# An attention and mixture-of-experts layer on one core: routing weights turned by VectorE in blocks of 32 by 32

### What does this kernel compute?

```python
# x: 2 batches of 512 tokens, 256 wide; 32 experts of width 96, 8 of them for a token
x = x + layernorm(attention(layernorm(x)))
z = layernorm(x)                                    # per token
router_logits = z @ gate_w.T                        # (1024, 32)
probs = softmax(router_logits)
top_w, top_i = top_k(probs, 8)
top_w = top_w / top_w.sum(-1, keepdims=True)
comb = zeros(1024, 32); comb[t, top_i] = top_w      # routing weights
g = einsum("th,ehi->eti", z, gate_proj)
u = einsum("th,ehi->eti", z, up_proj)
o = einsum("eti,eih->eth", silu(g) * u, down_proj)
y = einsum("eth,te->th", o, comb)
x = x + layernorm(y)
```

### What does the change do?

The logits' stationary operand is taken with a stride: tile `t` of the logits holds tokens `4i + t` and no longer tokens `128t + i`. The routing weights then have token `4i + t` on partition `i`. VectorE's transpose turns each block of 32 partitions by 32 experts, and writes with a stride of 4 elements, so that partition `32q + e` holds the weights of expert `e` for the 128 tokens `128q` to `128q + 127`. One store of 128 rows of 512 bytes puts them in the DRAM tensor, whose layout is as before. The identity products, ScalarE's copies and the waits for them go.

```diff
-        combT = sb("combT", [EXPERTS, BATCHES, TOKENS])
+        comb_turned = sb("comb_turned", [P, BATCHES, P])
...
+            def store(b):
+                sp.dma_start(comb_rows[b].rearrange("e (q f) -> q e f", q=4),
+                             comb_turned[:, b, :]).then_inc(comb_stored, 16)
...
             for b in range(BATCHES):
-                sp.wait_ge(combT_ready, b + 1)
-                sp.dma_start(comb_rows[b], combT[:, b, :]).then_inc(comb_stored, 16)
+                sp.wait_ge(turned_ready, b + 1)
+                store(b)
                 sp.wait_ge(comb_stored, 16 * (b + 1))
...
                         mm = product(bank(BANK_LOGITS[b])[:, 2 * t * EXPERTS:2 * (t + 1) * EXPERTS],
-                                     z[:, b, k, t * P:(t + 1) * P], gw[:, k, :], n == 0, n == 2 * KD - 1)
+                                     z[:, b, k, :].rearrange("p (i t) -> p t i", t=TILES)[:, t], gw[:, k, :],
+                                     n == 0, n == 2 * KD - 1)
                 mm.then_inc(logits_psum, 1)
-            def turn_weights(b):
-                pe.wait_ge(comb_ready, b + 1)
-                for t in range(TILES):
-                    mm = nc.tensor.transpose(bank(BANK_COMB)[0:EXPERTS, t * P:(t + 1) * P], comb[:, b, t, :], ident)
-                mm.then_inc(combT_psum, 1)
...
             def turn_back(b):
-                pe.wait_ge(combT_ready, BATCHES)
...
             gate(0, 1, 1)
-            turn_weights(0)
             pe.wait_ge(shifted_ready, 1)
             up(0, 1, 1)
-            projection(1, range(2))
-            pe.wait_ge(combT_ready, 1)
-            projection(1, range(2, TILES))
+            projection(1, range(TILES))
...
-            turn_weights(1)
             for s in range(CHUNKS - 4, CHUNKS):
...
-            def weights_turned(b):
-                act.wait_ge(combT_psum, b + 1)
-                nc.scalar.copy(combT[:, b, :], bank(BANK_COMB)[0:EXPERTS, :]).then_inc(combT_ready, 1)
...
             split_gu(2, 0, 2)
-            weights_turned(0)
             silu(0, 0)
...
-                step(s % 2, s, (s + 2) % CHUNKS, (s + 1) % CHUNKS,
-                     (lambda: weights_turned(1)) if s == CHUNKS - 4 else None)
+                step(s % 2, s, (s + 2) % CHUNKS, (s + 1) % CHUNKS)
...
                 nc.vector.tensor_tensor(comb[:, b], chosen[:, b],
                                         rsum[:, b, :].unsqueeze(2).to_broadcast([P, TILES, EXPERTS]),
                                         ALU.mult).then_inc(comb_ready, 1)
+                dve.wait_ge(comb_ready, b + 1)
+                nc.vector.transpose(comb_turned[:, b, :].rearrange("p (i t) -> p t i", t=TILES),
+                                    comb[:, b]).then_inc(turned_ready, 1)
```

More of the change, by code:

```diff
@@ L153, in attention_moe_kernel @@
         BANK_LOGITS = (3, 7)
-        BANK_COMB = 6
         BANK_TURNED_Y = 4
@@ L242, in attention_moe_kernel @@
         comb_ready = sem("comb_ready")
-        combT_psum = sem("combT_psum")
-        combT_ready = sem("combT_ready")
+        turned_ready = sem("turned_ready")
         comb_stored = sem("comb_stored")
```

### Where does the old version spend its time?

One profiled execution on the slowest core, in us unless ns is written; L12 is line 12 of the kernel. 1 busy time (PEld: TensorE's weight loads), 2 busy tenths in 40 slices (PEclk: granted clock), 3 DMA queues, 4 the chain that ended last, 5 costly groups with the idle time before them and its releaser, 6 DMA issues.

```text
span 255.4 us, 3821 instructions
## 1 busy us (share of the span) xinstructions
PE 246.7 (97%) x1168; PEld 201.9 (79%) x1168; DVE 172.6 (68%) x341; ACT 137.9 (54%) x272; POOL 126.2 (49%) x113
## 2 busy tenths in 40 slices
PE   7999999999999999999999999999999999999991
PEld 2688889886888888878888888888888888888880
DVE  3768658378798767586656658976666566666645
ACT  3568681825665564585555445555555554545432
POOL 1422311227657555446565537656574756556512
PEclk9999999999999999999999999999999999999997
DMA  6999910164000000000004700110000000000002
GB/s 206 350 429 422 423 71 3 37 193 108 0 3 1 0 0 3 0 0 0 1 3 126 205 8 3 42 42 0 0 0 0 0 0 0 0 0 0 0 3 82
DMA packets 7709, 17.64 MB, mean 69 GB/s; under 512 B 1488, under 2 KB 4688, under 8 KB 6928
## 3 DMA queue, kind: packets, MB, share of 16 engines
q1 hardware_dynamic: 7424, 17.22, 19.2%
q10 hardware_dynamic: 272, 0.26, 0.3%
HBM read 16.29 MB, written 1.18 MB: 68 GB/s over the span
## 4 chain that ended last, share of the span: by engine, by line
PE 84%; DVE 7%; ACT 3%; DMA 2%; issue 1%; POOLq 0%; DVEq 0%; POOL 0%; SPq 0%; ACTq 0%
PE psum L408 49%; PE psum L397 32%; DVE split L1128 2%; PE psum L423 2%; DMA w_att<-in_w_qkvo 2%; ACT split L803 1%; PE psum L590 1%; DVE stats L949 1%; DVE y_sb L1030 1%; DVE glu L1138 1%; DVE glu L1134 1%; DVE glu L1152 1%; ACT L787 1%; POOLq L54 0%; PE psum L531 0%
## 5 line engine op out<-in xcount | busy, mean ns | idle before, releaser
L341 POOL TENSOR_TENSOR guL<-w_raw,guH 128x512 fp32r<-128x512 f32 x48 | 64.1, 1336 | 81.9 <-ACT guH L770 81.9
L408 PE MATMUL psum<-zH,guH 128*128 128x512 f32 x192 | 75.5, 393 | 0.0
L408 PE MATMUL psum<-zH,guL 128*128 128x512 f32 x192 | 74.8, 389 | 0.0
L397 PE MATMUL psum<-split 128*128 128x512 f32 x270 | 69.3, 391 | 0.8 <-DVE split L1128 0.8
L1128 DVE TENSOR_TENSOR split<-glu,split 128x512 fp32r<-128x512 f32 x48 | 49.5, 1032 | 28.0 <-ACT split L803 27.9
L345 POOL TENSOR_TENSOR split<-w_raw,split 128x256 fp32r<-128x256 f32 x47 | 50.4, 1072 | 21.0 <-ACT split L775 21.0
L397 PEld LDWEIGHTS psum<-split 128*128 128x128 f32 x270 | 50.2, 188 | 12.5 <-DVE split L1128 1.7
L408 PE MATMUL psum<-zL,guH 128*128 128x512 f32 x192 | 59.2, 389 | 0.0
L803 ACT CAST split<-glu 128x512 fp32r<-128x512 f32 x48 | 29.8, 622 | 32.0 <-DVE glu L1138 23.9
L770 ACT CAST guH<-w_raw 128x512 fp32r<-128x512 f32 (+1 forms) x48 | 29.8, 622 | 24.8 <-PE psum L408 24.8
L797 ACT ACTIVATE glu<-psum 128x512 f32<-128x512 f32 x48 | 28.6, 597 | 27.1 <-PE psum L408 18.4
(11 more groups left out here) (115 smaller groups left out, 196.3 us busy)
## 6 DMA issues: line engine op xcount, KB each, us to landing
w_raw<-in_ffn_w SPq DMA_DIRECT2D x6, 1536.0 KB, 16.4
turned<-comb_rows SPq DMA_DIRECT2D x12, 128.0 KB, 3.0
kv<-comb_rows SPq DMA_DIRECT2D x12, 128.0 KB, 3.1
w_att<-in_w_qkvo SPq DMA_DIRECT2D x4, 256.0 KB, 4.8
out<-att SPq DMA_DIRECT2D x8, 128.0 KB, 1.8
x_sb<-in_x SPq DMA_DIRECT2D x3, 256.0 KB, 5.0
turned<-comb_rows SPq DMA_DIRECT2D x8, 64.0 KB, 2.0
kv<-comb_rows SPq DMA_DIRECT2D x8, 64.0 KB, 2.1
```

The costliest lines, as they stand in the source:

```text
L341: nc.gpsimd.tensor_tensor(guL[:, j, :], w_raw[:, c, 0:GU], guH[:, j, :], ALU.subtract).then_inc(guL_ready, 1)
L397: return nc.tensor.matmul(dst, lhs, rhs, start=start, stop=stop)
L408: mm = nc.tensor.matmul(dst, a, right[second], start=start and n == 0, stop=stop and n == last)
```

### What were the times without the change?

| | |
|---|---|
| median of 3 runs | 257.92 us (257.8 to 257.98) |
| the profiled execution: its time | 257.43 us |
| its span, first to last instruction | 255.4 us |
| granted TensorE clock, mean | 0.993 |
| TensorE matmuls busy | 246.7 us, 97% |
| TensorE weight loads busy (overlap the matmuls) | 201.9 us, 79% |
| VectorE busy | 172.6 us, 68% |
| ScalarE busy | 137.9 us, 54% |
| GpSimd busy | 126.2 us, 49% |
| share of TensorE in the chain that ended last | 84% |
| DMA | 17.64 MB in 7709 packets, 1488 of them under 512 B |

### Did it help?

Change in run time: +2.4%.

The changed kernel took 263.92 us (median of 4 runs, 263.16 to 264.4) against 257.86 us (257.54 to 257.98) for the kernel before: a ratio of 1.0237, 95% interval 1.0217 to 1.0257. It is 6.1 us slower, where 0.8 us faster was forecast.

What follows compares the result with a forecast made beforehand. TensorE was taken to bound the kernel at both places where the change acts. 257.92 us less 0.9 for the identity products gave 257.0; 0.1 for small losses made it 257.1 us, range 256.5 to 258.9.

Steps and rivals of the forecast that it cites:

- The four identity products of each batch leave TensorE's path: On TensorE's chain of waits in both batches: removing the products on the routing weights saves 0.44 + 0.44, about 0.9 us.
- VectorE's new transpose: One added per batch, 0.3 to 0.5 us; VectorE idle in the first, should fit a 0.58 us gap in the second.
- The store of 512-byte rows and ScalarE's copies lie off the path: Store of 128 rows of 512 bytes for 32 of 2048, and removed copies of turned weights: both claimed off the chain.
- The strided loads: Routing product's stationary operand, every fourth token at 16-byte stride: the open point, no cost counted in the sum.
- The other case: Routing product's 32 loads each slowed by 0.1 to 0.19 us on TensorE's path: 3 to 6 us lost, chance about one in four.

### Why was the prediction wrong?

The forecast was 257.1 us, 0.8 us under the kernel before; measured were 263.92 us, 6.1 us over it. The main cause is the stationary operand of the routing product (the 32 small products, 16 per batch, that make the logits), which is now read at a stride of 16 bytes. With adjacent tokens put back there and all else of the change kept, the kernel took 256.79 us against 263.92 us with the stride and 257.71 us for the kernel before beside it. The stride costs 7.1 us, and the rest of the change gains 0.9. The 7.1 us have two parts.

**The loads, 3.9 us.** A load of 128 by 128 fp32 took 329 ns at a stride of 16 bytes, 196 ns at 8 bytes and 192 ns with adjacent elements. The products behind these loads stream 64 columns only, so the loads set the pace: 0.233 us a product in place of 0.11, 32 times, all of it on TensorE, which the kernel waits for. With the stride cut to 8 bytes and all else of the change kept, the kernel took 256.93 us. The Trainium skill, "SBUF — State Buffer", under "Door 1: The DMA port swizzle", says that the memory is read in lines of 16 bytes, that full rate needs at least two hits in a line, and that each step to a new line costs. The step between 8 and 16 bytes (196 and 329 ns) agrees with that, though no run shows that it is the reason. The same paragraph also calls a stride of four fp32 elements free; measured, it is not.

**The clock, about 3.1 us.** In the profiled run of the changed kernel the granted clock of TensorE fell from 2.4 to 1.2 GHz shortly behind each routing stretch, for about 3.4 us, during wide products (512 columns) that run back to back. In the first batch the 12 products behind it took 4.42 us in place of 2.83, and in the second the fall cost 1.5 us. The strided read isn't needed for a fall: with adjacent tokens and each routing product made twice the clock still fell behind one of two stretches (the kernel took 261.93 us, of which 3.6 us are the added products). Nor is the strided read or the length of the stretch enough: with the strided loads kept and a product of 256 columns put behind each but the last of a batch, the clock stayed at 1.00 behind both stretches, though they were longer, and the kernel took 261.49 us, 2.4 us less than without these 30 added products. Ahead of the falls lay stretches of 2.8 to 3.7 us in which TensorE ran products of 64 columns alone; behind the two of 1.8 us in the kernel before there was no fall. The Trainium skill, "TensorE: Matmul & The Clock Gate", Part 1, says that the clock is set by how busy TensorE has been of late. The run with the added products agrees with that. But TensorE's matmul row shows no idle time ahead of the falls, so its busy share doesn't warn of them. Whether a given stretch brings a fall varies: with half of the tiles strided it came behind one of two (260.18 us). With the stride alone put into the kernel before, the clock stayed up behind the first stretch in the profiled run, and at the second it fell at 103.4 us, within the stretch, and stayed down for 6.8 us. What decides that was not found out.

The steps one by one:

- **The four identity products of each batch leave TensorE's path, -0.9 us: right.** With adjacent tokens put back the kernel was 0.92 us under the kernel before, and their two pieces of 0.44 us are gone from the chain of waits.
- **VectorE's new transpose, put at 0.3 to 0.5 us, fits into the engine's gap in the second batch: right.** It takes 0.41 to 0.42 us, and in the kernel with adjacent tokens it ended ahead of the next work on the chain, at 112.47 against 112.59 us:

```profile
112.05 0.42 DVE L1106 STREAM_TRANSPOSE comb_turned<-comb 128x128 f32<-128x128 f32 x1
112.59 1.48 DVE L1117 TENSOR_TENSOR split<-glu,split 128x512 fp32r<-128x512 f32 x1
```

- **The store of 512-byte rows and ScalarE's copies lie off the path: nothing speaks against it.** With the transpose and the store in place, and the copies gone, the gain of 0.92 us was that of the identity products alone (0.88 us).
- **The strided loads, put at nothing in the sum, with a chance of about one in four for a loss: this step failed.** The mechanism was named: each of the 32 loads slower by 0.1 to 0.19 us, all of it on TensorE's path. Measured were 0.12 us more for each, 3.9 us in all. But the likeliest case had it at zero on no row at all, and the range, which ended at 258.9 us, left it out. The change gave TensorE's critical path 32 instances of an operation whose price nobody had seen.
- **The other case, a slowing of the loads that ends at about 260 to 263 us: too low, for want of the clock.** It counted the loads and not what a longer stretch of thin products does to the products behind it. By the loads alone the kernel would have taken 260.7 us (256.8 + 3.9, a sum and not a run); the falls of the clock made it 263.9.

### What carries over to other kernels?

Look at the stride of a stationary operand before anything else when an access pattern moves onto TensorE: two fp32 elements apart cost next to nothing here (196 ns a load against 192), four made each load 1.7 times as long (329 ns). Where the products are as narrow as the 64 columns here, the loads set the pace, and a stretch of them that gets longer can also cost clock for the wide products behind it. Read the granted clock in stretches of a microsecond or two, also where TensorE shows no gap. Saving eight products is worth 0.9 us only as long as the others keep their price.

### What did the runs show that I had not expected?

- The clock fell to half although TensorE's rows show no idle time: in the changed kernel at 44.4 us, 0.9 us after the end of a routing stretch of 3.7 us, and back about 3.4 us later.
- Work added for nothing made the kernel faster: 30 products of zeros behind the strided ones took the time from 263.92 to 261.49 us, since the clock stayed up.
- A strided load took less time beside the filler's loads, 308 ns against 329, and the pace per pair of routing product and filler was 0.26 us: the filler's own load of 98 ns hid under the slow one for the greater part. A strided load also kept its pace while the clock was at 0.50: with the stride alone put into the kernel before, the last pair began 0.47 us behind the one before, as at the full clock, and its loads took 330 ns.
- The times spread more where the clock falls: with adjacent tokens and each routing product made twice, four runs lie 3.3 us apart (261.81 to 265.09 us, mean clocks of 0.988 to 0.990 for the three short ones and 0.978 for the long one). With adjacent tokens alone five runs lie within 0.3 us, at mean clocks of 0.994 to 0.999.
